# Two cross attentions of a two-layer decoder: weights loaded a stage early, scores begun after the first projection, semaphore clears moved into the next stage

## The chip, the cores and the metric

The kernel runs on one core of a Trainium2 chip. The metric is the device time of one execution in microseconds (us), lower is better. The profile is one further execution. The core's engines are called by the profile's names: PE (matrix multiply; PEld is its weight load), DVE (vector), ACT (activation), POOL (GpSimd) and SP, which here only issues DMAs, waits and clears semaphores.

## The reference, cut to what matters

```python
# x: (2, 1024, 256), ctx: (2, 77, 256); float32
x = ln(x + window_attention(x, W))                      # stage window
x = ln(x + cross_0(x, ctx, mask))                       # stage x0
x = ln(x + moe_0(x))                                    # stage m0: 8 experts, top 2
x = ln(x + slot_attention(x))                           # stages d, t, e
x = ln(x + cross_1(x, ctx, ctx))                        # stage x1
x = ln(x + moe_1(x))                                    # stage m1

# cross_0: 16 heads of 16
Q = x @ Wq + bq;  K = ctx @ Wk + bk;  V = ctx @ Wv + bv
A = softmax(Q K^T / 4 * mask + (mask - 1) * 1e10)
out = (A @ V) @ Wo + bo
# cross_1: Q, K, V from layernormed x and ctx; O = A @ V + Q
out = ln1(O) @ Wo + bo + O
```

## The kernel before, in words

The 2048 rows of x stand in SBUF as T = 16 tiles of 128 rows (`X`, 8 tiles for each batch row). The program is a chain of eight stages: `window_attention` (window), `cross_attention` layer 0 (x0), `moe` layer 0 (m0), `slot_projections` (d), `causal_attention` (t), `slot_layers` (e), `cross_attention` layer 1 (x1), `moe` layer 1 (m1). Each stage opens a block in which every engine has a queue of its own in the order in which the code writes it; semaphores (`Signal`) order the engines among each other. A block ends behind a barrier of all engines. A `Signal` made in a stage is cleared by SP after that block's end, one instruction for each semaphore, and then a second barrier (`nc.all_engine_barrier()` in `decoder`, L2789 to L2812) follows before the next stage. Counted in the code, the stages have 30 (window), 48 (x0), 20 (m0), 17 (d), 12 (t), 28 (e) and 47 (x1) such semaphores. The router of x0 and m0 has 11 more, cleared after m0's second barrier, and `Handover` another 11, cleared after t's second barrier: these hold up SP alone, not the other engines.

A cross attention has a head and a loop. The head: SP loads the biases, the context and four weights of 256 KB (`weight`, issued at L700). PE transposes x in four groups of four tiles (`turn_x(g)`, L868), DVE copies each group out (`turn_x_out(g)`, L1213/1215), PE multiplies it by Wq (`project(g)`, L878: 8 matmuls, PSUM banks 4 and 5), and ACT takes the result with its bias into `qT_all` (`project_out(g)`, L1092/1095). In x1, PE also transposes the queries back (`turn_q(g)`, L886) and ACT copies them out (`turn_q_out(g)`, L1104), and sums of the scaled Wo are made (`sum_wo`, `wo_out`). Between these, `turn_ctx`, `make_keys` (L903), `make_values` (L910) and four `place_values(u)` (L932) prepare keys and a block form of the values; DVE takes them (`turn_ctx_out`, `keys_out`, `values_out`, `place_out(u)`, L1255). POOL adds the bias `bo` to x in four groups (`add_bo`, L769). The head ends with a wait for all four `q_out` ahead of the first score.

The loop runs over tiles, each engine on another tile at step s. PE: `score(s)` (L978, 16 matmuls into banks 0 to 3), then `turn(n, r)` (L987, 10 transposes through banks 4 and 5) and `mix(n)` (L1021, 20 matmuls) of the tile n = s - 3 (x0) or s - 2 (x1). x0: DVE `mask_scores(s)` (L1309), POOL `add_less(s)` (L780), DVE `maxima(s-1)` (L1313), POOL `lower(s-1)` (L775), ACT `exps(s-2)` (L1139). x1: DVE `half_maxima(s)` (L1319), ACT `copy_scores` (L1135), POOL `lower`, ACT `exps(s-1)`. Five tiles of probabilities fit (`NM = 5`), so scores can run some tiles ahead of the mixes.

Around the cross attentions: during x0, SP clears the queues of the experts in HBM (17 MB, L2763) and, once x0's tables are made, loads the last expert's weights (2 MB, L2758). m0 waits for these weights (`weights_loaded`). In d, SP issues the same clear for layer 1 ahead of the stores of `d_part_q` (L1589), for which ACT waits at L1708.

## Time and profile before

| | |
|---|---|
| time, median of 3 runs | 1742.42 us (1741.74 to 1744.23) |
| the profiled execution, its own time | 1742.59 us |
| its span in the profile | 1740.7 us |
| mean granted PE clock | 0.928 |
| PE / PEld / DVE / ACT / POOL busy | 87% / 66% / 48% / 40% / 29% |
| x0 | from 72.3 to about 265 us |
| x1 | from 1191.8 to 1382.7 us |

The profile's times are from the start of the span. A row of the timeline gives the start, the duration, the engine and line, the operation, its tiles (out<-in) and a count; in square brackets stands how long the engine had been idle, and what released it. `SPq`, `POOLq` and so on are the queues of the engines: their rows are issues of DMAs, or waits and barriers. `experts_w`, `v_all` and `x_att` are large buffers that several tiles share, so a row's tile name is often that of the buffer.

### The profile page before, as it was taken

To read this page: it belongs to the slowest core of one execution; us is meant where nothing else is said; L and a number is where in the kernel's file an instruction comes from. 1 tells how busy PE (TensorE), PEld (TensorE's weight loads), DVE (VectorE), ACT (ScalarE), POOL (GpSimd) and SP (SyncE) were. 2 spreads that over 40 slices of the span, in tenths; PEclk is the share of its full clock that TensorE was granted. 3 is DMA by queue.
4 is the path that set the end of the run, shared out by engine and by line. 5 is a ranking of instruction groups with operands and counts; after the bars stand their busy time and mean duration, and the time that the engine had idled before them with its cause. 6 is when DMAs were issued, how large, how long until landed. Compare 5 with 4: busy or idle time off the path is not lost. (4 is left out here: it accounts for less than half of the span.)

```text
span 1740.7 us, 29028 instructions
## 1 busy us (share of the span) xinstructions
PE 1512.2 (87%) x9966; PEld 1155.0 (66%) x9966; DVE 840.0 (48%) x2045; ACT 702.4 (40%) x1129; POOL 498.5 (29%) x504
## 2 busy tenths in 40 slices
PE   7679957999998698999999698996897599999993
PEld 4458856999997574344443265664675499999992
DVE  3537862444443674776676073543456334323332
ACT  2125513333332464266666532221474231444442
POOL 4548745222222124100000011111456333122222
PEclk9879978999999798699999998998899699999997
DMA  9591124222222979022520150001000122232333
GB/s 280 201 336 65 50 98 151 38 38 37 38 38 28 334 224 148 34 38 42 67 42 3 36 242 1 1 0 33 1 2 1 67 102 81 47 50 47 48 49 109
DMA packets 101606, 141.16 MB, mean 81 GB/s; under 512 B 11133, under 2 KB 89419, under 8 KB 99147
## 3 DMA queue, kind: packets, MB, share of 16 engines
q1 hardware_dynamic: 87162, 120.59, 24.6%
q0 software_dynamic: 14304, 18.75, 6.7%
q8 instruction: 82, 1.34, 0.3%
q14 instruction: 58, 0.47, 0.1%
HBM read 73.25 MB, written 66.06 MB: 80 GB/s over the span
## 5 line engine op out<-in xcount | busy, mean ns | idle before, releaser
L2510 PE MATMUL ps<-m_rowsT,v_all 128*128 128x128 f32 x2496 | 297.2, 278 | 3.8 <-DVE m_rowsT L2622 3.8
L2510 PEld LDWEIGHTS ps<-m_rowsT,v_all 128*128 128x128 f32 x2496 | 289.3, 193 | 16.9 <-DVE m_rowsT L2626 10.1
L2520 PE MATMUL ps<-experts_w,m_hid 128*128 (+1 forms) x1064 | 245.4, 379 | 2.1 <-DVE m_out L2659 1.3
L2445 POOL DMA_INDIRECT sums<-m_out,m_rows x78 | 121.1, 1552 | 406.2 <-DVE m_out L2659 213.9
L2046 ACT ACTIVATE experts_w<-ps 128x512 f32<-128x512 f32 (+1 forms) x304 | 167.8, 574 | 134.4 <-PE ps L2008 93.7
L2520 PEld LDWEIGHTS ps<-experts_w,m_hid 128*128 128x128 f32 x1064 | 194.8, 190 | 25.4 <-issue 2.9
L2077 DVE TENSOR_REDUCE t_nm<-ps 128x1 f32<-128x1024 f32 (+7 forms) x176 | 177.5, 1028 | 70.8 <-PE ps L1977 68.9
L2565 ACT ACTIVATE v_all<-experts_w 128x2048 f32 x78 | 148.3, 1903 | 22.2 <-issue 20.4
L2644 DVE TENSOR_TENSOR m_hid<-ps,m_gate 128x512 f32<-128x512 f32 x55 | 38.0, 691 | 192.1 <-ACT m_gate L2574 191.9
L2005 PE MATMUL ps<-experts_w 98*128 98x512 bf16 (+3 forms) x384 | 114.7, 333 | 6.4 <-ACT experts_w L2046 4.3
L1976 PE MATMUL ps<-experts_w 96*128 96x512 bf16 (+3 forms) x384 | 108.5, 362 | 9.5 <-POOLq L1928 5.5
L2571 ACT ACTIVATE m_hid<-m_hid 128x1024 f32<-128x1024 f32 x39 | 41.2, 1056 | 171.9 <-DVE m_hid L2640 171.9
L2574 ACT ACTIVATE m_gate<-ps 128x512 f32<-128x512 f32 x55 | 32.8, 597 | 188.3 <-PE ps L2510 188.3
L2640 DVE TENSOR_TENSOR m_hid<-ps,m_b 128x1024 f32<-128x1024 f32 x39 | 47.8, 1225 | 108.6 <-PE ps L2510 108.6
L2005 PEld LDWEIGHTS ps<-experts_w 98*128 98x128 bf16 x384 | 36.8, 98 | 71.8 <-ACT experts_w L2046 60.1
L775 POOL TENSOR_TENSOR x_att<-x_att,x_top 128x1232 f32<-128x1232 f32 x32 | 73.4, 2292 | 37.4 <-ACT x_att L1135 35.6
L2020 PE MATMUL ps<-experts_w,t_vq 128*32 128x512 f32 (+3 forms) x768 | 81.8, 498 | 0.2 <-ACT experts_w L2046 0.2
L2234 ACT ACTIVATE e_probs<-ps,e_nmax 128x256 f32<-128x256 f32 (+1 forms) x32 | 25.4, 794 | 138.6 <-DVE e_nmax L2270 138.6
L1945 POOL COPY t_vq<-v_all 128x128 f32<-128x128 f32 x32 | 9.4, 294 | 218.3 <-PE ps L2020 214.8
L1976 PEld LDWEIGHTS ps<-experts_w 96*128 96x128 bf16 x384 | 32.7, 102 | 52.8 <-DVE t_nm L2077 33.3
L2510 PE MATMUL ps<-m_rT,experts_w 128*128 128x128 f32 x512 | 63.1, 284 | 0.0
L2510 PEld LDWEIGHTS ps<-m_rT,experts_w 128*128 128x128 f32 x512 | 61.9, 200 | 0.4
(412 smaller groups left out, 2684.8 us busy)
## 6 DMA issues: line engine op xcount, KB each, us to landing
queue_rows<-zeros SPq DMA_DIRECT2D x16, 2080.0 KB, 18.6
experts_w<-in_w_L SPq DMA_DIRECT2D x8, 2048.0 KB, 19.2
experts_w<-in_w_L SPq DMA_DIRECT2D x9, 1536.0 KB, 15.7
m_rows<-queue_rows SPq DMA_DIRECT2D x78, 130.0 KB, 2.1
experts_w<-q_parts SPq DMA_DIRECT2D x48, 128.0 KB, 4.7
experts_w<-k_parts SPq DMA_DIRECT2D x48, 128.0 KB, 7.5
v_all<-sums SPq DMA_DIRECT2D x8, 512.0 KB, 6.6
q_parts<-d_part_q SPq DMA_DIRECT2D x4, 768.0 KB, 7.5
```

The lines of the kernel that those rows point to most:

```text
L775: pool.tensor_tensor(att[:, m, :, 0:S2], att[:, m, :, 0:S2], top[:, m, :].unsqueeze(2).broadcast_to((P, H, S2)), ALU.subtract).then_inc(lo ...
L1976: last = nc.tensor.matmul(ps[:, at, off:off + hi - lo], qk[0:NR, h, t * P:w], kk[0:NR, h, lo:hi], start=True, stop=hi < w)
L2005: last = nc.tensor.matmul(ps[:, 4 + n % 2, k * w:(k + 1) * w], ks[q % SLOTS][0:NRS, h, t * P:(t + 1) * P], qs[q % SLOTS][0:NRS, h, lo:lo + w],
L2020: last = nc.tensor.matmul(ps[32 * h:32 * h + 32, 6 + half, lo:HALF], vq[q % NU][:, t, h, :], pT[:, (q * NGR + g) % NB, h, lo:HALF], start= ...
L2046: nc.scalar.activation(pT[:, (q * NGR + g) % NB, heads[0]:heads[-1] + 1, lo:HALF], ps[:, 4 + n % 2, 0:len(heads) * (HALF - lo)].rearrange( ...
L2077: nc.vector.tensor_reduce(nm[:, q % 2, heads[0]:heads[-1] + 1, t], src, AX.X, ALU.max, negate=True).then_inc(taken.sem, 1)
L2445: pool.indirect_dma_start(sums, bass.IndirectOffsetOnAxis(ap=rows[:, r % NB, :].bitcast(U32)[:, D:D + 1], axis=0), out[:, (lead + r) % 3, ...
L2510: last = nc.tensor.matmul(ps[:, 2 + 2 * m + c // 4, (c % 4) * P:(c % 4 + 1) * P], entering, row, start=(k == 0), stop=(k == DC - 1))
L2520: last = nc.tensor.matmul(ps[:, 1, 0:D], hid[:, n % 2, c * P:(c + 1) * P], leaving, start=(c == 0), stop=(c == FC - 1))
L2565: nc.scalar.activation(enterw[:, r % 2, :], W[:, bass.ds(e * WE, IN)], ACT.Copy).then_inc(weights_ready.sem, 1)
L2571: nc.scalar.activation(hid[:, m, :], hid[:, m, :], ACT.Gelu).then_inc(acted.sem, 1)
L2640: nc.vector.tensor_tensor(hid[:, m, :].rearrange("p (c q) -> p c q", c=FC), ps[:, 2 + 2 * m:4 + 2 * m, :].rearrange("p a (c q) -> p (a c) ...
```

## The change

Five things are done.

1. `Semaphores` replaces the clears at a stage's end. A semaphore is listed under the stage in which it may be cleared, and SP clears it in the queue of that next stage (`clear_former`): in x0, x1, m1 and e behind the stage's first loads, in m0 behind the first five fetches, in t behind its definitions and ahead of the loop, in d ahead of everything. The second barrier is gone; the block's own barrier stays. The last stage's semaphores are still cleared at the end.
2. The four weights of a cross attention (and for x0 the context) are loaded by SP in the stage before: in window behind the loads of x, in e behind its own loads, both ahead of the experts' early weights. The tiles `a_ra` and `a_y` of window move into `v_all` beside the context.
3. The head now ends after `project(0)` and `make_values`. `score(0)` follows at once; `project(1)` to `project(3)`, `turn_x(2)`, `turn_x(3)`, all `turn_q`, `sum_wo` and all `place_values` go into a new function `beside(s)` that PE and DVE call in steps 0 to 2 of the loop, behind `score(s)` (DVE: behind the first operation on the scores).
4. Banks: groups 2 and 3 of `turn_x` and all `turn_q` use banks 6 and 7 in place of 0 to 3, with waits for the placed values that use these banks too. `turn(0)` waits for all four `q_out`, since it shares banks 4 and 5 with the projections.
5. In x0, DVE adds `bo` to the first two groups of x ahead of the loop, and POOL to the last two in steps 2 and 3. In x1, POOL does its four `add_bo` in steps 2 to 5.

```diff
+class Semaphores:
+    def make(self, name, stages=1):
+        cx = ExitStack()
+        sem = cx.enter_context(self.nc.semaphore(name))
+        self.ended.setdefault(self.stage + stages, []).append((cx, sem))
+        return sem
+    def clear_former(self, sp):
+        for _, sem in self.ended.get(self.stage, []):
+            sp.sem_clear(sem)
+    def next_stage(self):
+        for cx, _ in self.ended.pop(self.stage, []):
+            cx.close()
+        self.stage += 1
...
 class Signal:
-        self.sem = sem if sem is not None else cx.enter_context(nc.semaphore(name))
-        if sem is None:
-            cx.callback(nc.sync.sem_clear, self.sem)
+        self.sem = sem if sem is not None else sems.make(name, stages)
...
+def load_weights(sp, weights, a, layer, signal):
+    for n, name in enumerate(WEIGHTS):
+        sp.dma_start(weights[:, n, :, :], a[f"L{layer}_xattn_{name}"].rearrange("(k p) n -> p k n", p=P)).then_inc(signal.sem, 16)
...
             load(bqk[:, 0, :], a[L + "bq"], loaded_q)
             if not first:
-                weight("Wq", loaded_q)
-            load(ctx[:, :, :], a["ctx_1024"].rearrange("b s d -> s b d"), loaded_kv)
-            if first:
-                weight("Wq", loaded_q)
-            weight("Wk", loaded_kv)
+                load(ctx[:, :, :], a["ctx_1024"].rearrange("b s d -> s b d"), loaded_kv)
             load(bqk[:, 1, :], a[L + "bk"], loaded_kv)
-            weight("Wv", loaded_kv)
...
-            weight("Wo", loaded_o)
+            sems.clear_former(sp)
             if first:
                 router.load(sp, a)
...
# POOL, x0
-                pool.wait_ge(loaded_o.sem, 16 * NO)
-                for g in range(NG):
-                    pool.wait_ge(x_turned.sem, g + 1)
-                    add_bo(g)
                 for s in range(T + 6):
                     if s < T:
                         add_less(s)
                     if 0 <= s - 1 < T:
                         lower(s - 1)
+                    if s in (2, 3):
+                        pool.wait_ge(x_turned.sem, s + 1)
+                        add_bo(s)
...
# PE
             def turn_x(g):
-                if not first:
-                    reach(pe, qt_out, g - 1)
                 reach(pe, x_out, g - 1)
+                if g >= 2:
+                    pe.wait_ge(kv_out.sem, g + 2)
...
             def turn_q(g):
                 pe.wait_ge(q_out.sem, g + 1)
+                if g < 2:
+                    pe.wait_ge(x_out.sem, g + 3)
+                else:
+                    pe.wait_ge(kv_out.sem, 7)
+                reach(pe, qt_out, g)
...
+            def beside(s):
+                if s == 0:
+                    if not first:
+                        sum_wo()
+                    project(1)
+                    place_values(0)
+                    turn_x(2)
+                    if not first:
+                        turn_q(0)
+                elif s == 1:
+                    project(2)
+                    place_values(1)
+                    turn_x(3)
+                    if not first:
+                        turn_q(1)
+                elif s == 2:
+                    project(3)
+                    place_values(2)
+                    place_values(3)
+                    if not first:
+                        turn_q(2)
+                        turn_q(3)
             turn_x(0)
             if first:
+                pe.wait_ge(weights_in.sem, 16 * (len(WEIGHTS) + 1))
                 turn_ctx()
-                turn_x(1)
+            turn_x(1)
+            if first:
                 make_keys()
-                project(0)
-                make_values()
...
+            project(0)
+            if not first:
                 turn_ctx()
-                turn_q(1)
...
                 make_keys()
...
+            make_values()
...
-            pe.wait_ge(q_out.sem, NG)
-            if not first:
-                pe.wait_ge(qt_out.sem, NG)
...
             def score(n):
+                if n == 0:
+                    pe.wait_ge(x_out.sem, 2)
+                    pe.wait_ge(kv_out.sem, 2)
+                if n % G == 0:
+                    pe.wait_ge(q_out.sem, n // G + 1)
...
             def turn(n, r):
                 if r == 0:
                     pe.wait_ge(exped.sem, n + 1)
+                    if n == 0:
+                        pe.wait_ge(q_out.sem, NG)
...
# ACT, x0: project_out(s + 1) in steps 0 to 2; x1:
+                    if s == 2:
+                        project_out(3)
+                        turn_q_out(2)
+                        turn_q_out(3)
                     for r in range(3):
...
+                    if s < 2:
+                        project_out(s + 1)
+                        turn_q_out(s)
                     if 0 <= s - 1 < T:
                         exps(s - 1)
...
# DVE, x0, ahead of the loop
+                for g in range(2):
+                    own_x = X[:, g * G:(g + 1) * G, :]
+                    nc.vector.tensor_tensor(own_x, own_x, bo[:, :].unsqueeze(1).broadcast_to((P, G, D)), ALU.add).then_inc(bo_in.sem, 1)
...
+            def beside(s):
+                if s == 0:
+                    if not first:
+                        dve.wait_ge(loaded_o.sem, 16 * NO)
+                        wo_out()
+                    dve.wait_ge(consts.sem, 1)
+                    place_out(0)
+                    turn_x_out(2)
+                elif s == 1:
+                    place_out(1)
+                    turn_x_out(3)
+                elif s == 2:
+                    place_out(2)
+                    place_out(3)
...
# decoder
-                window_attention(nc, X, ident, ps, a, spare, route0["load_early"])
-                nc.all_engine_barrier()
+                        def load_ahead(sp):
+                            load_weights(sp, weights, a, 0, weights_in)
+                            sp.dma_start(context_rows(room), a["ctx_1024"].rearrange("b s d -> s b d")).then_inc(weights_in.sem, 16)
+                            route0["load_early"](sp)
+                        window_attention(nc, sems, X, ident, ps, a, spare, room[:, CONTEXT:], load_ahead)
+                        sems.next_stage()
...
-        nc.all_engine_barrier()
+        sems.next_stage()
+        sems.clear_last()
```

## Rows read from the trace of the kernel before

**Rows 1.** The page, busy time of each engine and its share of the span

```profile
PE 1512.2 (87%) x9966; PEld 1155.0 (66%) x9966; DVE 840.0 (48%) x2045; ACT 702.4 (40%) x1129; POOL 498.5 (29%) x504
```

**Rows 2.** Timeline, last and first instructions around four ends of blocks

```profile
2.54 0.63 POOL L159 MEMSET a_xT<- 128x128 f32 x4 [0.42 <-POOLq L2780]
...
69.67 0.41 DVE L311 TENSOR_SCALAR X<-a_y,a_mv,a_rstd 128x256 f32<-128x256 f32 x1 [0.66 <-POOL a_rstd L196]
72.31 0.33 SPq L700 DMA_DIRECT2D x_bqk<-in_L_xattn_bq  x1
...
991.40 0.43 DVE L2099 TENSOR_TENSOR v_all<-ps,t_inv 128x256 f32<-128x256 f32 x1
994.24 0.40 SPq L2160 DMA_DIRECT2D e_pK<-in_L_attn_pK  x1
...
1375.53 4.04 ACT L1156 ACTIVATE X<-x_att,x_lean,x_rstd 128x256 f32<-128x256 f32 x8 [3.98 <-DVE x_lean L1410]
1382.72 0.37 SPq L354 DMA_DIRECT2D m_rwT<-in_L_ffn_router_w  x1
```

**Rows 3.** Timeline of PE, head and first tiles of x0

```profile
79.32 0.77 PE L896 MATMUL ps<-ident,v_all 77*128 77x77 f32 x4 [5.02 <-DMA x_bv<-in_L_xattn_bv]
...
83.64 4.18 PE L878 MATMUL ps<-v_all,x_Wq 128*128 128x512 f32 x8
...
90.26 3.60 PE L878 MATMUL ps<-v_all,x_Wq 128*128 128x512 f32 x8
...
102.27 5.18 PE L878 MATMUL ps<-v_all,x_Wq 128*128 128x512 f32 x8 [2.18 <-DVE v_all L1213]
107.29 1.28 PE L932 MATMUL ps<-experts_w,x_place 77*128 77x128 f32 x10
...
113.94 1.41 PE L978 MATMUL ps<-x_keys,experts_w 32*128 32x154 f32 x16
...
126.04 2.49 PE L987 MATMUL ps<-ident,x_att 128*128 128x128 f32 x10 [1.51 <-ACT x_att L1139]
...
149.43 1.09 PE L987 MATMUL ps<-ident,x_att 128*128 128x128 f32 x8
```

**Rows 4.** Timeline of DVE, and one row of POOL, in x0

```profile
90.65 1.28 DVE L1213 COPY v_all<-ps 128x512 f32<-128x512 f32 x2
...
114.05 0.82 DVE L1255 TENSOR_TENSOR experts_w<-ps,x_owner 128x640 f32<-128x640 f32 x1 [2.32 <-PE ps L932]
...
115.49 1.51 DVE L1309 TENSOR_TENSOR x_att<-ps,experts_w 128x616 f32<-128x616 f32 x2 [0.20 <-PE ps L978]
...
119.95 1.43 DVE L1313 TENSOR_REDUCE x_top<-x_att 128x16 f32<-128x1232 f32 x1
...
94.81 2.35 POOL L769 TENSOR_TENSOR X<-X,x_bo 128x1024 f32<-128x1024 f32 x1 [1.88 <-PE ps L868]
```

**Rows 5.** Groups of instructions by form, x0's loop, POOL (busy, mean ns, idle before)

```profile
L780 POOL TENSOR_TENSOR x_att<-x_att,experts_w 128x1232 f32<-128x1232 f32 x16 | 41.8, 2609 | 32.0 <-DVE x_att L1309 32.0
L775 POOL TENSOR_TENSOR x_att<-x_att,x_top 128x1232 f32<-128x1232 f32 x16 | 37.0, 2315 | 0.9 <-DVE x_top L1313 0.9
```

**Rows 6.** Timeline of PE, head and first tiles of x1

```profile
1199.21 6.24 PE L878 MATMUL ps<-experts_w,x_Wq 128*128 128x512 f32 x8 [3.67 <-DVE experts_w L1215]
...
1239.23 1.41 PE L978 MATMUL ps<-x_keys,experts_w 32*128 32x154 f32 x16
...
1254.40 1.10 PE L987 MATMUL ps<-ident,x_att 128*128 128x128 f32 x8
```

**Rows 7.** Stretch of x1's head: length, busy time of PE, PEld, DVE, ACT, POOL, then PE clock and DMA

```profile
1205.00:1239.20 34.20, 27.08 (x142) 18.65 (x140) 9.53 (x18) 9.91 (x24) 9.27 (x4) 0.99 0.00 0
```

**Rows 8.** Timeline, start of m0

```profile
269.62 3.71 ACT L2565 ACTIVATE v_all<-experts_w 128x2048 f32 x2 [19.59 <-issue]
...
272.34 5.55 PE L2510 MATMUL ps<-m_rowsT,v_all 128*128 128x128 f32 x32 [1.96 <-DVE m_rowsT L2622]
```

**Rows 9.** Timeline of ACT in d, behind the clear of the queues

```profile
632.87 0.60 ACT L1708 ACTIVATE d_part_q<-ps 128x512 bf16<-128x512 f32 x1 [2.24 <-DMA q_parts<-d_part_q]
```

More of the change, by code:

```diff
@@ L833, in _ @@
                 power(var, 1, cmv, crstd, S2, slice(0, B)).then_inc(rs.sem, 1)
-                pool.wait_ge(wo_ready.sem, 1)
-                pool.drain()
-                for g in range(NG):
-                    add_bo(g)
                 for s in range(T + 4):
@@ L935, in _ @@
             turn_x(0)
             if first:
+                pe.wait_ge(weights_in.sem, 16 * (len(WEIGHTS) + 1))
                 turn_ctx()
-                turn_x(1)
+            turn_x(1)
+            if first:
                 make_keys()
-                project(0)
-                make_values()
-                for g in range(1, NG):
-                    if g + 1 < NG:
-                        turn_x(g + 1)
-                    project(g)
-                    if g >= 2:
-                        place_values(g - 2)
@@ L948, in _ @@
-                place_values(2)
-                place_values(3)
-            else:
-                turn_x(1)
-                project(0)
-                turn_q(0)
-                turn_x(2)
-                project(1)
+            project(0)
+            if not first:
                 turn_ctx()
-                turn_q(1)
-                turn_x(3)
                 make_keys()
-                project(2)
-                make_values()
-                turn_q(2)
-                sum_wo()
-                project(3)
-                place_values(0)
-                turn_q(3)
-                for u in range(1, 4):
-                    place_values(u)
@@ L1016, in mix @@
                     pe.wait_ge(kv_out.sem, 7)
+                    if not first:
+                        pe.wait_ge(qt_out.sem, NG)
                 for r in range(3):
@@ L1050, in _ @@
                     score(s)
+                beside(s)
                 if first and s == T:
@@ new lines, in decoder @@
+                    sems.next_stage()
+                    hand = Handover(sems)
+                    moe(nc, sems, XE, W, v_all, ident, ps, a, scratch, route0, 0, router=made[0], moments=moments, spread=spread, hand=hand)
+                    sems.next_stage()
+                slot_projections(nc, sems, XE, ident, ps, scratch, v_all, spare, W[:, 0:EARLY], spread, zeros, route1["clear"], hand)
+                sems.next_stage()
+            causal_attention(nc, sems, ident, ps, scratch, v_all, v_all, spare, W[:, 0:EARLY], hand)
@@ new lines, in decoder, with load_ahead @@
+            sems.next_stage()
+        with nc.sbuf_tensor("x1_weights", [P, len(WEIGHTS), DC, D], F32) as weights:
+            weights_in = Signal(sems, "x1_weights_in", stages=2)
+            def load_ahead(sp):
+                load_weights(sp, weights, a, 1, weights_in)
+                route1["load_early"](sp)
+            slot_layers(nc, sems, XE, ident, ps, a, v_all, spare, load_ahead)
+            sems.next_stage()
+            cross_attention(nc, sems, weights, weights_in, X, ident, ps, a, spare, 1, xn=v_all)
+            sems.next_stage()
@@ L2815, in features @@
+        moe(nc, sems, XE, W, v_all, ident, ps, a, scratch, route1, 1, result=out)
+        sems.next_stage()
+        sems.clear_last()
 def features(v):
```

151 lines of the change are left out of this document (76 added, 75 removed).

## Prediction

> **What bounds the kernel now.** I read the page first [rows 1]: PE is busy for 87% of the span, every other engine for at most half. No engine can be relieved by a change of order alone, so what can be gained is PE's idle time at the ends of stages and in the heads of the two cross attentions. I then read the timeline around each end of a block, then PE's timeline through the heads, then the other engines' rows for what PE waits for, and last the granted clock by stretches.
>
> In x0 the reader is to see three times, all from the stage's start at 72.31 [rows 2, 3]: PE's second piece of work starts only at 7.0, held for 5.02 by a DMA; the first score comes at 41.6; the transposes of tile 0 at 53.7, those of tile 4 at 77.1. Between tile 0 and tile 4 the step is (149.43 - 126.04) / 4 = 5.85. From there PE is without gaps, so what counts for x0 is when tile 4's transposes start. In x1 the start is 1191.85: first score at 47.4, tile 1's transposes at 62.6 [rows 6]. There PE is busy for 27.08 of 34.20 at clock 0.99 [rows 7], the work is the same afterwards, and so less is to be had.
>
> **The ends of stages.** The first block, before window, has no clears and no second barrier: 0.42 from POOL's last instruction to the next [rows 2]. The end of window (30 clears) takes 72.31 - 70.08 = 2.23, that of x1 (47 clears) 1382.72 - 1379.57 = 3.15. The 17 clears between them cost 0.92, or 0.054 each; 30 of them are 1.62, and 0.61 is left for two barriers, so about 0.2 for the second. What the change leaves should be the 0.42.
>
> - window to x0: 2.23 - 0.42 = 1.8.
> - x0 to m0: 48 clears and a barrier, 2.8, would be freed, but ACT's copy of the first expert's weights starts at 269.62 behind the last weights' DMA, which is issued from x0's tables and not from the stage's start. Half of its 3.71 must pass before PE may start: 271.5, against 272.34 now [rows 8]. Gain 0.8, and I take 0.7 since m0's first fetches now share the queues with that load.
> - m0 to d: 20 clears and a barrier, 1.3. But in d SP now makes 31 clears ahead of the 17 MB clear, and the store of `d_part_q` behind it already holds ACT for 2.24 [rows 9]. These DMAs run back to back, so their end doesn't move: ACT will wait for 3.5. PE had 0.66 to spare there (ACT's result at 634.19, the matmuls at 634.85). So 1.3 - 0.65 = 0.6.
> - d to t: 17 clears and a barrier, 1.1.
> - t to e: SP issues at 994.24 what PE waits for, 2.41 behind DVE's last end (the 12 clears, the barrier and Handover's 11 clears): 2.41 - 0.42 = 2.0.
> - e to x1: 28 clears and a barrier, 1.7.
> - x1 to m1: 3.15 - 0.42 = 2.7.
> - the end: a barrier less, 0.2.
>
> Sum 10.8. The moved clears (at most 48 x 0.054 = 2.6) stand in SP's queue behind loads; queued behind them are x0's router loads and the 17 MB clear, needed over 100 us later, and m0's sixth fetch, which waits for a finished tile anyway. If each end gave its clears only, without the barriers, the sum would be 9.
>
> **x0's head**, from the stage's start, at full clock once PE is warm; durations from [rows 3 to 5], each hand-over 0.05. The weights are there, so PE goes on without the 5.02: x's group 0, the context, group 1 until 4.3 (at half clock), keys until 6.5. The first copy of x waits only for the small bias and ends at 3.6. Project(0) takes 4.2 until 10.6, the values 1.9 until 12.4, score(0) until 13.1. PE: project(1) 3.6 until 16.7, place_values(0) 1.3 until 17.9. DVE: values 13.1, the two additions of `bo`, the router's constants 0.5, then mask_scores(0) 1.5. The additions (128x1024 on DVE) have no row: 0.82 for 640 elements makes 1.3 by elements, POOL's 2.35 is the bound above, the 0.82 that below; 1.3 is nearest. Mask_scores(0) then ends at 17.7, just under the cover of PE; at 2.35 each it would add 2.
>
> From there PE and DVE hand to and fro, as groups 2 and 3 and the placed values share banks 6 and 7: place_out(0) 18.8, turn_x(2) 19.9, its copy 21.2, project(2) 24.8, place_values(1) 26.1, out 26.9, turn_x(3) 28.0, copy 29.3, project(3) 32.9, place_values(2) 34.2, out 35.0, place_values(3) 36.3, out 37.1. Maxima(1) is queued behind this on DVE: 38.5. POOL waits for it and is next the late one: lower 2.3, add_bo 2.4, add_less 2.6, lower 2.3, add_bo 2.4, add_less 2.6, lower 2.3, that is 16.9 until 55.4; exps(3) 1.25 until 56.7. Tile 3's transposes start there, tile 4's one step of 5.85 later, at 62.6. Before: 77.1. Gain 14.5. If POOL held nobody up, tile 4 would start four steps behind 37.2, at 60.6 (gain 16.5); with POOL's additions and two falls of the clock (1.6 each, 5.18 against 3.60) it is 9.
>
> **x1's head** in the same way. The bias lands at about 3.6 without Wq ahead of it, copies until 6.7, project(0) 5.2 to 11.4 at half clock (6.24, [rows 6]), context 12.0, keys 14.1, values 15.9, score(0) 16.7 (before 47.4), sum_wo 18.4, project(1) 22.0, place_values(0) 23.2, out 24.1, turn_x(2) 25.2, copy 26.8, turn_q(0) 27.9, score(1) 28.6, project(2) 32.1, place_values(1) 33.3, out 34.2, turn_x(3) 35.3, copy 36.8, turn_q(1) 37.9, score(2) 38.6, project(3) 42.1, place_values(2) 43.3, out 44.2, place_values(3) 45.6, out 46.5, turn_q(2) 47.6, its copy 48.8, turn_q(3) 50.0, copy 51.2. ACT's turn_out(0) stands behind that copy, interleaved with copy_scores(2), so mix(0) ends at 55.3 and tile 1 starts at 56.0. Before: 62.6. Gain 6.5. The scores come 31 us earlier and nearly all of that is lost again, since tile 0's transposes still wait for all projections: what is gained is the overlap with the first scores and PE's idle 3.67 at the start. Bounds: 9 if project(0) runs at full clock, 2 if the clock falls at one of the two idle times of 1.6 that this order makes.
>
> The early loads cost nothing: 1.2 MB in window and 1 MB in e, behind all that those stages wait for, in stages of 70 and 198 us.
>
> **Sum.** 10.8 + 14.5 + 6.5 = 31.8. The profiled execution took 1742.59, 0.2 from the median of 1742.42: 1742.6 - 31.8 = 1710.8.
>
> **The clock.** PE ran through x1's head at 0.99 of the full 2.4 GHz [rows 7] with idle times of up to 1.36 between its groups; behind x0's idle 2.18 a projection took 5.18 against 3.60 [rows 3], so for a while it had the lower level, 1.2 GHz. The new idle times (0.7 to 1.1 in x0, 0.9 to 1.7 in x1) lie between. The Trainium skill ("TensorE: Matmul & The Clock Gate", the section on psum-queue depth-cycling) says that short idles between groups of matmuls, as PE cycles through PSUM banks, can make the clock oscillate; by that rule these chains would not stay warm, which is the last rival. Of the rows, 34 us of x1 speak against it and one place in x0 for it.
>
> **Rivals.**
> - A. The clock falls in x1's chain and stays low until the loop: two projections 2.6 each, three placings 0.95 each, four groups of transposes 0.9 each, 11.7 together. x1 is then 5 slower than before, and the whole 1722.5. Its idle times of 1.7 exceed the 1.36 that held. Chance 0.13.
> - B. The ends don't shrink: something else, a drain or the arrival of the slowest engine, fills the place of clears and barrier. Against it stands the even 0.054 per clear. 1710.8 + 9 = 1720. Chance 0.09.
> - C. x0's POOL chain grows, as POOL's operations or DVE's additions run longer beside each other: at 2.35 per DVE addition and 2.8 per add_less, 3 more on the path, and a clock fall of 1.6: 1715.5. Chance 0.14.
> - D. Slower: PE stays at half clock from the first score through tile 3 in both stages. Price: x0 projections 7.9, placings 3.8, transposes 1.8, four tiles 7.6, 21; x1 the same and keys, values, sums and query transposes 8.6, 30; together 51, 1762. It decides from 63% of that work at half clock. Chance 0.04.
> - The forecast, both heads shorter and all ends: 1711, own range 1706 to 1716. Chance 0.57. The remaining 0.03 lies below.
>
> The range from 1705 to 1722 leaves out D, half of A and the lowest. Within 0.2% (3.5 us, about what a measurement of this kernel can tell from no change) needs 28 of the 31.8 to be lost, 0.02. Faster 0.94, slower 0.04.
>
> **What would show it.** Each block's end at about 0.4 and no SP row of clears ahead of loads; first scores 12 to 14 (x0) and 16 to 18 (x1) behind the stage's start; x0's tile 4 at 60 to 65; x1's tile 1 at 53 to 59; m0 starting 0.7 earlier relative to x0's tables; ACT's wait in d at 3 to 4. Wrong are the forecasts if the clock is 0.5 in the new chains, if POOL's rows between the first two lowers are longer than given, or if a load other than the weights holds x0's start.

## The result, and the profile after

The changed kernel took 1722.46 us (median of 4 runs, 1713.10 to 1725.30), the kernel before 1742.08 beside it: a ratio of 0.987, 95% interval 0.985 to 0.989 (the quotient of the two medians is 0.989). It is 19.6 us faster by the medians; 31.8 were forecast, and 1722.46 lies at the upper edge of the range of 1705 to 1722. The runs of the changed kernel lie 12 us apart, those of the kernel before 3 (in later sessions 12 as well), so one profile may not stand for the others. The same kernel was timed twice more, in other sessions: 1713.77 (ratio 0.983, 0.981 to 0.985) and 1715.56 (0.985, 0.984 to 0.987), both inside the forecast's own range of 1706 to 1716. The median over all its 14 runs is 1715.1, some 28 us below the kernel before.

The profiled execution took 1721.7, with a span of 1720.5. First the page, busy time of each engine; against [rows 1] PE, PEld and ACT are within 2 us. DVE has 7.3 more: 2.4 are two additions that POOL did before, and 4.0 are one operation that lasted longer, told below:

```profile
PE 1510.4 (88%) x9966; PEld 1155.9 (67%) x9966; DVE 847.3 (49%) x2047; ACT 701.8 (41%) x1129; POOL 493.6 (29%) x502
```

The ends of the stages, timeline of the changed kernel (window to x0, t to e, x1 to m1; compare [rows 2]):

```profile
69.52 0.41 DVE L339 TENSOR_SCALAR X<-v_all,a_mv,a_rstd 128x256 f32<-128x256 f32 x1 [0.66 <-POOL a_rstd L224]
70.21 0.33 SPq L748 DMA_DIRECT2D x_bqk<-in_L_xattn_bq  x1
...
980.93 0.42 DVE L2171 TENSOR_TENSOR v_all<-ps,t_inv 128x256 f32<-128x256 f32 x1
981.70 0.40 SPq L2232 DMA_DIRECT2D e_pK<-in_L_attn_pK  x1
...
1358.64 4.04 ACT L1208 ACTIVATE X<-x_att,x_lean,x_rstd 128x256 f32<-128x256 f32 x8 [3.99 <-DVE x_lean L1478]
1362.93 0.38 SPq L382 DMA_DIRECT2D m_rwT<-in_L_ffn_router_w  x1
```

From the last end to SP's first row it is now 0.28, 0.35 and 0.25, where it was 2.23, 2.41 and 3.15.

PE in x0's head and first tiles (compare [rows 3]; the stage starts at 70.21):

```profile
75.42 3.60 PE L918 MATMUL ps<-v_all,x_weights 128*128 128x512 f32 x8
78.86 1.89 PE L954 MATMUL ps<-x_weights,x_ctxT 128*77 128x256 f32 x8
80.67 0.81 PE L1029 MATMUL ps<-x_keys,experts_w 32*128 32x154 f32 x16
...
87.31 1.07 PE L908 MATMUL ps<-ident,X 128*128 128x128 f32 x8 [1.08 <-DVE experts_w L1313]
...
125.69 1.09 PE L1040 MATMUL ps<-ident,x_att 128*128 128x128 f32 x8 [0.46 <-ACT x_att L1191]
...
135.72 2.31 PE L1040 MATMUL ps<-ident,x_att 128*128 128x128 f32 x10
143.04 1.09 PE L1040 MATMUL ps<-ident,x_att 128*128 128x128 f32 x8
```

The wait of 5.02 for a DMA is gone, the first score comes 10.5 after the start (41.6 before), and tile 3's transposes at 55.5 (71.3 before). But from tile 3 to tile 4 (135.72) it takes 10.0, where a step of 5.85 was forecast, and tile 4's ten transposes run at half clock: 2.31 for them, and 7.3 to tile 5. The reason stands in the timelines of DVE and POOL at that place:

```profile
127.38 1.43 DVE L1381 TENSOR_REDUCE x_top<-x_att 128x16 f32<-128x1232 f32 x1
129.48 4.68 DVE L1434 TENSOR_SCALAR X<-x_y,moments,x_yrstd 128x256 f32<-128x256 f32 x1 [0.68 <-POOL x_yrstd L825]
134.08 0.41 DVE L1424 TENSOR_TENSOR x_y<-ps,X 128x256 f32<-128x256 f32 x1
...
126.67 2.26 POOL L816 TENSOR_TENSOR x_att<-x_att,x_top 128x1232 f32<-128x1232 f32 x1
128.89 0.55 POOL L825 TENSOR_TENSOR x_yrstd<-moments,x_half 128x1 f32<-128x1 f32 x1
129.42 2.37 POOL L821 TENSOR_TENSOR x_att<-x_att,experts_w 128x1232 f32<-128x1232 f32 x1
131.75 2.25 POOL L816 TENSOR_TENSOR x_att<-x_att,x_top 128x1232 f32<-128x1232 f32 x1
```

Look at the second row. The norm of tile 0 takes 4.68 us for 256 elements a partition, where the same operation takes 0.40 at 206.92, with nothing of POOL's beside it. POOL began `add_less` 0.06 us before it, and the norm is over 0.16 after POOL's second operation. DVE, stuck, writes x_y late, and PE idles 3.99 before `turn_o`. In the trace of before this norm was held too, but for 0.3 only, since POOL's operation beside it was nearly over. First POOL's operation and the norm in the timeline of before, then the undisturbed norm in that of the changed kernel:

```profile
145.30 2.39 POOL L780 TENSOR_TENSOR x_att<-x_att,experts_w 128x1232 f32<-128x1232 f32 x1 [0.71 <-DVE x_att L1309]
...
147.14 0.70 DVE L1366 TENSOR_SCALAR X<-x_y,moments,x_yrstd 128x256 f32<-128x256 f32 x1
...
206.92 0.40 DVE L1434 TENSOR_SCALAR X<-x_y,moments,x_yrstd 128x256 f32<-128x256 f32 x1
```

POOL seems to hold something that the norm needs. The sharpest sign is where the norm ends: in the 14 profiles of this case, every norm of x0's tiles 0 and 1 that overlaps with an operation of POOL (26 of 28) ends 0.14 to 0.16 after the end of one. Not every operation of DVE is held so: x_y (L1424, `ps` and X) took 0.42 at 123.52, inside POOL's operation of 122.09 to 124.35. The Trainium skill ("SBUF — State Buffer", the section on who interferes with whom) has the rule: a `tensor_scalar` in the mode with two ports shares a pair of ports with GpSimd, and whoever issues first keeps it for the whole instruction while the other blocks fully. The trace agrees in that the later one, 0.06 behind, stood until POOL's operation was over. That it then stood through POOL's next operation as well goes beyond that rule; in three other profiles below the norm got in between the two.

x1's head, timeline of PE, the first profile of the changed kernel (start at 1176.80; compare [rows 6]):

```profile
1182.07 3.67 PE L918 MATMUL ps<-experts_w,x_weights 128*128 128x512 f32 x8 [1.75 <-DVE experts_w L1273]
...
1190.56 0.81 PE L1029 MATMUL ps<-x_keys,experts_w 32*128 32x154 f32 x16
...
1201.70 1.94 PE L931 MATMUL ps<-ident,experts_w 128*128 128x128 f32 x8 [1.71 <-DVE experts_w L1273]
1203.57 1.41 PE L1029 MATMUL ps<-x_keys,experts_w 32*128 32x154 f32 x16
...
1235.76 1.09 PE L1040 MATMUL ps<-ident,x_att 128*128 128x128 f32 x8
```

The transposes of q at 1201.70 take 1.94 and the second score 1.41, against 1.06 and 0.81 at full clock. The clock fell behind the idle 1.71, and twice more before tile 0. The same stretches as windows (length, then busy time of PE, PEld, DVE, ACT, POOL, then clock and DMA), from the first score to tile 0's transposes and around the first fall:

```profile
1190.56:1230.34 39.78, 31.04 (x169) 21.54 (x169) 12.71 (x19) 11.32 (x23) 4.54 (x2) 0.84 0.00 1
...
1200.70:1208.20 7.50, 6.50 (x29) 4.11 (x30) 2.36 (x4) 2.59 (x6) 0.77 (x1) 0.54 0.01 2
```

m0's start, timeline of the changed kernel (compare [rows 8]):

```profile
257.60 3.71 ACT L2641 ACTIVATE v_all<-experts_w 128x2048 f32 x2 [20.23 <-DMA experts_w<-in_w_L]
...
260.28 6.39 PE L2586 MATMUL ps<-m_rowsT,v_all 128*128 128x128 f32 x32 [1.66 <-DVE m_rowsT L2698]
...
268.74 5.47 PE L2586 MATMUL ps<-m_rowsT,v_all 128*128 128x128 f32 x32 [1.85 <-DVE m_rowsT L2698]
...
277.72 3.73 PE L2586 MATMUL ps<-m_rowsT,v_all 128*128 128x128 f32 x32
```

The last weights are issued at 248.68 and ACT goes on 8.92 later (before, 261.34 and 269.62: 8.28). And the first two experts take 6.39 and 5.47 where they took 5.55 and 3.84 (3.73 at full clock): the clock is at its upper level only from the third on. At last ACT in d, which answers to [rows 9]:

```profile
623.41 0.60 ACT L1779 ACTIVATE d_part_q<-ps 128x512 bf16<-128x512 f32 x1 [3.54 <-DMA q_parts<-d_part_q]
```

### The profile page after: what moved, and what is told of

It is laid out like the page before. It is cut to its first block and busy times, and to the rows that moved or that the text cites. A ratio compares the mean times of both kernels' runs of the same rounds, so it can differ in the third digit from the quotient of the medians.

```text
span 1720.5 us, 28958 instructions
## 1 busy us (share of the span) xinstructions
PE 1510.4 (88%) x9966; PEld 1155.9 (67%) x9966; DVE 847.3 (49%) x2047; ACT 701.8 (41%) x1129; POOL 493.6 (29%) x502
## 5 line engine op out<-in xcount | busy, mean ns | idle before, releaser
L2118 ACT ACTIVATE experts_w<-ps 128x512 f32<-128x512 f32 (+1 forms) x304 | 167.7, 574 | 134.0 <-PE ps L2080 93.3
L2641 ACT ACTIVATE v_all<-experts_w 128x2048 f32 x78 | 148.3, 1903 | 22.6 <-DMA experts_w<-in_w_L 20.2
## 6 DMA issues: line engine op xcount, KB each, us to landing
experts_w<-in_w_L SPq DMA_DIRECT2D x8, 2048.0 KB, 14.1
```

The source lines that it names most:

```text
L2118: nc.scalar.activation(pT[:, (q * NGR + g) % NB, heads[0]:heads[-1] + 1, lo:HALF], ps[:, 4 + n % 2, 0:len(heads) * (HALF - lo)].rearrange( ...
L2641: nc.scalar.activation(enterw[:, r % 2, :], W[:, bass.ds(e * WE, IN)], ACT.Copy).then_inc(weights_ready.sem, 1)
```

## The experiments

Each kernel was timed in four to six executions. The time of each stands beside the kernel before in the same session, which had medians of 1744.06 (first four), 1744.62 (next four) and 1743.49 (last four).

**again.** The changed kernel, unaltered.

> The changed kernel once more, unaltered, to see which of its losses repeat. Its first profile lost against the forecast 3.9 us in x0's head, 2.5 in m0's first two experts, 2.9 in x1's head and 1.7 in x1's tail. Theory (a collision of DVE and POOL that the order makes, and a clock that falls by chance): the norm of tile 0 in x0 takes 4 to 5 us again and tile 5's transposes come again 72.8 us after the stage's start, while the half-clock stretches in m0's first experts, x1's head and x1's tail lie elsewhere or are missing, and the times spread over 8 to 12 us (1713 to 1725). Rival (all four are fixed by the order): the second profile has the same four losses, each within 0.3 us.

1713.77 (1712.17 to 1717.09); the profile's span was 1711.5. The norm was again 4.67 long and tile 5 came at 72.5. m0's third expert came 14.65 after its first, not 17.44. x1's tile 1 came at 55.8, not 59.0, and x1 took 183.06 from its first row to m1's, not 186.13. Here project(0) of x1 ran at half clock (6.44) and everything from there to tile 1 at full. First PE's timeline, then a window over the same chain:

```profile
1176.16 6.44 PE L918 MATMUL ps<-experts_w,x_weights 128*128 128x512 f32 x8 [2.15 <-DVE experts_w L1273]
...
1197.86 1.06 PE L931 MATMUL ps<-ident,experts_w 128*128 128x128 f32 x8 [1.72 <-DVE experts_w L1273]
1198.85 0.81 PE L1029 MATMUL ps<-x_keys,experts_w 32*128 32x154 f32 x16
```

```profile
1190.00:1221.00 31.00, 22.25 (x141) 14.89 (x140) 10.02 (x14) 9.94 (x21) 4.51 (x2) 1.00 0.00 1
```

There is the same idle 1.72 before the same transposes, and a clock of 1.00. So two of the four losses are gone. Two stayed: the collision, and the tail of x1, where tiles 14 and 15 are again 11.0 apart (9.35 before). Of the 9.0 between the two spans, 3.1 lie in x1, 2.8 in m0's first experts, 2.0 in x0 and 1.3 in the window stage, which no theory had.

**ends_back.** Each stage's semaphores are cleared at its end.

```diff
     def clear_former(self, sp):
-        for _, sem in self.ended.get(self.stage, []):
-            sp.sem_clear(sem)
+        return
     def next_stage(self):
-        for cx, _ in self.ended.pop(self.stage, []):
-            cx.close()
         self.stage += 1
+        for cx, sem in reversed(self.ended.pop(self.stage, [])):
+            self.nc.sync.sem_clear(sem)
+            cx.close()
```

> The changed kernel with the semaphores cleared at each stage's end again. Theory: the prediction's 10.8 us for seven ends is right, so this takes 10 to 12 us more than the changed kernel, about 1733. Rival A (the ends' gain is hidden behind transfers, the last weights in m0's start and the storing of q_parts in d): 4 to 6 us more, about 1728. Rival B (the clears cost more than the rows showed, as all engines wait at a second barrier too): over 14 us more.

1726.47 (1724.16 to 1729.64), 12.7 above `again` in the same session: over the 10 to 12 expected, but neither the 4 to 6 of Rival A nor over 14. In x1's end the clears now lie on SP alone (timeline):

```profile
1363.16 0.11 POOL L2513 MEMSET m_half<- 128x16 f32 x1 [3.31 <-POOLq L620]
...
1365.89 0.38 SPq L382 DMA_DIRECT2D m_rwT<-in_L_ffn_router_w  x1
```

The other engines go on at 1363.16, and only SP is 2.7 late, with the loads that they wait for next. At the ends of window and e SP is 1.7 and 1.6 late in the same way. So this kernel undoes the clears, not the second barrier, and the 12.7 are no pure price of the ends: of the 11.4 between its span and that of `again`, about 9 lie at the ends and in the stages between them, and 3.3 in x1 itself, of which its head has 1.4 (tile 1 at 57.2 instead of 55.8). Two executions of the unaltered kernel differ there by 3.1. The run bears out the size of the forecast's 10.8, not the figure.

**bo_dve.** In x0, the additions of bo to groups 2 and 3 on DVE.

```diff
                     if 0 <= s - 1 < T:
                         lower(s - 1)
-                    if s in (2, 3):
-                        pool.wait_ge(x_turned.sem, s + 1)
-                        add_bo(s)
...
                         maxima(s - 1)
+                    if s in (1, 2):
+                        own_x = X[:, (s + 1) * G:(s + 2) * G, :]
+                        dve.wait_ge(x_turned.sem, s + 2)
+                        nc.vector.tensor_tensor(own_x, own_x, bo[:, :].unsqueeze(1).broadcast_to((P, G, D)), ALU.add).then_inc(bo_in.sem, 1)
```

> The changed kernel with x0's additions of bo to groups 2 and 3 moved from POOL to DVE, after the maxima of steps 1 and 2. Theory (POOL is continuously busy from 107.4 to 134.0 us and the norm of tile 0 collides with what it has queued): POOL loses 4.7 us of work in the chain, tile 0's norm falls to 0.4 to 1.2 us, and tile 5's transposes come 5 to 8 us earlier than the 72.8 after the stage's start; the time falls by 5 to 8, to about 1715. Rival (the norm's 4.68 us are an accident of that run, and DVE's chain is as long as POOL's): tile 5 comes 1 to 3 us earlier and the norm is short in the unaltered kernel too.

1714.74 (1711.52 to 1715.58): no lower than `again`. The 5 to 8 that were expected of the time didn't come. In x0 tile 5 moved as expected, though the norm still took 1.85 (0.4 to 1.2 expected): it began 0.68 behind POOL's operation instead of 0.11. Tile 4 came at 59.3, tile 5 at 65.6 (6.9 earlier), the last weights 171.02 after the start (176.51). But this profile's m0 had the slow start again (17.46), and t and e were each 1.5 longer than in `again`. A gain of 5.5 in one stage can thus be invisible in one comparison.

**x0_order_back.** In x0 the loop's `beside(0)` to `beside(2)` run ahead of the first scores, on PE and DVE, and ACT's `project_out(1)` to `(3)` with them; the weights stay early.

```diff
             make_values()
+            if first:
+                for s in range(3):
+                    beside(s)
...
                     score(s)
-                beside(s)
+                if not first:
+                    beside(s)
```

> The changed kernel with x0's projections, transposes and placements of groups 1 to 3 ahead of the first scores again (the weights still come a stage early, the clears stay, x1 is as changed). Theory (of the 11.6 us that x0's head gained, the earlier weights gave 3 to 5, the order the rest): tile 5's transposes come 6 to 9 us later than with the change, the time rises by 6 to 9. Rival (the collision took what the order gave, and the weights gave the gain): tile 5 comes within 3 us, the time within 3 us.

1734.72 (1725.55 to 1735.95), 21 above `again`. Tile 5 came at 85.2, 12.7 later and thus more than expected; the norm again took 4.68. 85.2 is even later than the 83.4 of the kernel before, which had no early weights. By this one profile that is what the earlier weights gave and the two additions in POOL's chain and the collision took. The 21 us are not all x0's: of the 22.0 between the spans x0 has 14.4, and 3.1 and 2.7 are x1 and m0 in their slow variants. Beside the first profile, which had the same variants, the span is 13.0 longer, 12.4 of it in x0.

**x1_fill.** Matmuls of no use in the idle gaps of x1's chain (their output goes where nobody reads).

```diff
                     place_values(0)
+                    fill(7, 3, copied, 2)
                     turn_x(2)
+                    fill(11, 3, copied, 2)
                     if not first:
                         turn_q(0)
```

(the same at step 1, and at step 2 six and nine ahead of `turn_q(2)` and `turn_q(3)`; `fill(times, bank, signal, value)` waits and transposes `ident` that many times)

> The changed kernel with matmuls of no use (128x128 transposes, 51 in all) in the idle gaps of TensorE between x1's steps 0, 1 and 2, so that it idles less there. Theory (the granted clock falls in x1's new chain in some executions, which puts tile 1's transposes at 59.0 after the stage's start where they could be at 55.8): tile 1 at 54.5 to 56.5, x1 183 us to m1's first row in the profile, a time of about 1714. Rival (x1's head is as long at full clock, its length is set by the waits of DVE and ACT, and the fillers only come on top): tile 1 at 59 to 62.

1715.52 (1710.63 to 1718.62); tile 1 at 55.8, x1 183.08. But this execution began x1 with project(0) at half clock, as `again` did, where the clock held without fillers too. Alone it shows only that the fillers cost nothing. Its x0 had the norm at 2.46 and tile 5 at 69.3, its m0 the slow start (17.84).

**m0_fill.** 30 such transposes ahead of m0's first rows.

```diff
             if first:
+                for _ in range(30):
+                    nc.tensor.transpose(ps[:, 7, 0:P], ident[:, :], ident[:, :])
                 weights_loaded(pe)
```

> The changed kernel with 30 transposes of 128x128 of no use on TensorE at the start of m0, where it idles some 8 us until the last weights have landed. Theory (m0's first two experts run at half clock because TensorE idled 16 us before; that costs 2.5 us in some executions and nothing in others): the first expert's 32 matmuls take 3.7 us and the second's 3.7, the first row of the third expert comes 14.7 after that of the first, and the times lie at the lower end of the changed kernel's (1712 to 1715). Rival (another thing, such as the weights still landing, slows the first experts): 17.4 as before.

1717.70 (1715.96 to 1721.53). A miss, though the second expert runs fast (timeline of PE):

```profile
249.59 6.39 PE L2601 MATMUL ps<-ident 128*128 128x128 f32 x30 [7.55 <-PEq L620]
259.99 0.66 PE L2568 MATMUL ps<-ident,m_rows 128*128 128x128 f32 x2 [4.01 <-DMA m_rows<-queue_rows]
262.21 5.56 PE L2586 MATMUL ps<-m_rowsT,v_all 128*128 128x128 f32 x32 [1.55 <-DVE m_rowsT L2700]
269.84 3.84 PE L2586 MATMUL ps<-m_rowsT,v_all 128*128 128x128 f32 x32 [1.85 <-DVE m_rowsT L2700]
```

First to third expert took 14.98, but `again`, without fillers, had 14.65, so the fillers aren't shown to be the reason. They ran at half clock for most of their 6.39, and behind the idle 4.01 the granted clock was 0.50. The first expert began 13.40 after the last weights' issue instead of 11.60 to 11.95: the weights landed 9.9 after their issue and the first rows later too. That takes back most of the 2.5.

**x1_order_back.** The edit of x0_order_back for x1 (`if not first:`), with ACT's `turn_q_out` too.

> The changed kernel with x1's projections, transposes and placements of groups 1 to 3 ahead of the first scores again (early weights, clears and x0 as changed). Theory (the order gives 2 to 7 us in x1, as POOL and DVE have their three steps ahead of tile 0's transposes done beside the projections): tile 1's transposes come 58 to 62 us after the stage's start, the time is 2 to 6 above the changed kernel's. Rival (TensorE's own work in the head, 37 us, sets the end in either order): within 2 us.

1728.90 (1726.98 to 1732.52), some 13 above the changed kernel (1715.1 over all its runs; x1_fill, in the same session, 1715.52). Tile 1 came at 64.9, x1 took 194.78: 8.7 to 11.7 more than in the changed kernel's profiles. Beside the profiles whose project(0) ran at full clock as here (first profile and norm_first: 186.13 and 187.69) it is 7.1 to 8.7, and tile 1 is 5.9 to 6.1 later. The order in x1 is worth more than I expected of it, and the clock was not at its full level in the old order with early weights either (0.87 through the head).

**all_three.** bo_dve, m0_fill and x1_fill together.

> The changed kernel with all three edits: x0's additions of groups 2 and 3 on DVE, 30 transposes of no use at m0's start, 51 in x1's head. Theory: 5.5 from x0 (lastly measured at the last weights' issue), up to 2.5 in m0 and up to 3 in x1 where the clock would have been low: about 1707 to 1710. Rival (what is gained in x0 is lost to the wait for the last weights and rows in m0, so that only the time of landing counts): 1712 or more.

1710.77 (1709.47 to 1713.83), 4.8 below x1_fill in the same session and just above the 1707 to 1710 expected. In this execution project(0) of x1 ran at full clock, as in the first profile, where three falls followed. With fillers in the gaps none did (window from the first score to tile 0's transposes):

```profile
1184.10:1218.70 34.60, 31.43 (x220) 23.15 (x220) 12.70 (x19) 11.33 (x23) 4.53 (x2) 1.00 0.00 0
```

From the first score to tile 0's transposes that is 34.6 instead of 39.8, and tile 1 comes at 53.9 instead of 59.0: the comparison that x1_fill could not give. It is one profile; the four profiles with project(0) at full clock and no fillers (first profile, norm_first, m0_fill, x0_order_back) have tile 1 at 58.8 to 59.0.

**again_2.** The changed kernel once more.

> The changed kernel a third time, unaltered, beside the three below. Theory (the time has steps, each from one place where an execution takes the long or the short way: the norm of tile 0 in x0 at 4.7 or 2.5 us, tile 5 then at 72.5 or 69.3 after the start; m0's first to third expert 17.4 or 14.7; x1's tile 1 at 59.0 or 55.8, m1 then 186.1 or 183.1 after x1's start): the profile shows each of the three at one of its two values, and the median lies between 1712 and 1723. Rival (a drift of the whole chip): stages without such a place, m1 above all, differ in length by 1 us or more between executions.

1715.56 (1713.69 to 1722.40). The norm took 2.47 this time, and tile 4 came at 63.0, tile 5 at 69.3 (timelines of DVE and POOL):

```profile
129.63 2.47 DVE L1434 TENSOR_SCALAR X<-x_y,moments,x_yrstd 128x256 f32<-128x256 f32 x1 [0.35 <-POOL x_yrstd L825]
...
129.57 2.38 POOL L821 TENSOR_TENSOR x_att<-x_att,experts_w 128x1232 f32<-128x1232 f32 x1
131.92 2.31 POOL L816 TENSOR_TENSOR x_att<-x_att,x_top 128x1232 f32<-128x1232 f32 x1
```

Here it got through between POOL's two operations; in the first profile it waited for both. m0 from first to third expert 14.64, x1 183.10. m1's length stays at 357.55 to 357.57 in all three profiles, so no drift of the chip shows. PE idled 1.77 behind this norm and tile 4's transposes ran at full clock (1.10), as in x1_fill, but in ends_back they took 2.03 behind the same 1.77; behind the 3.95 to 3.99 of the six profiles with the long norm they took 2.25 to 2.50.

**norm_first.** POOL waits for tile 0's norm.

```diff
                     if 0 <= s - 5 < T:
                         power_y(s - 5)
+                    if s == 5:
+                        pool.wait_ge(normed.sem, 1)
```

> The changed kernel, except that POOL waits for DVE's norm of tile 0 before it goes on to its next addition (one wait, at step 5). Theory (the norm lasts 4.7 us because POOL's two queued operations run beside it from its first moment; alone it is done in 0.4 to 0.7): the norm of tile 0 takes at most 0.7, tile 4's transposes come at 62 to 63 instead of 65.5, tile 5's at 69.0 to 69.6 instead of 72.5, the time falls by 2 to 3.5. Rival (the norm is long for another reason, or POOL, made to wait, is as late): the norm stays over 2 us, or tile 5 stays at 72 and more.

Timelines of DVE (two rows) and POOL (two rows):

```profile
129.29 0.41 DVE L1436 TENSOR_SCALAR X<-x_y,moments,x_yrstd 128x256 f32<-128x256 f32 x1 [0.67 <-POOL x_yrstd L825]
...
134.94 2.90 DVE L1436 TENSOR_SCALAR X<-x_y,moments,x_yrstd 128x256 f32<-128x256 f32 x1
...
129.78 2.38 POOL L821 TENSOR_TENSOR x_att<-x_att,experts_w 128x1232 f32<-128x1232 f32 x1 [0.53 <-DVE X L1436]
134.86 2.82 POOL L821 TENSOR_TENSOR x_att<-x_att,experts_w 128x1232 f32<-128x1232 f32 x1
```

With one wait the norm takes 0.41 instead of 4.68, tile 4 comes at 61.2 instead of 65.5, tile 5 at 69.5. The cause of the long norm is shown. But the collision moves on: tile 1's norm begins 0.08 behind POOL's next operation and takes 2.90. PE idles 1.78 behind it, tile 5's transposes run at half clock (2.49), and tile 6 comes at 76.9 (79.3 in the first profile, 75.8 in again_2). The time was 1718.00 (1713.97 to 1719.15), not below again_2, where 2 to 3.5 less were expected: its profile had both the slow start of m0 and the slow x1, and the 2 to 4 us in x0 don't show.

**best.** bo_dve, norm_first and x1_fill together.

> The changed kernel with x0's additions of groups 2 and 3 on DVE, the wait of POOL for tile 0's norm, and the 51 transposes of no use in x1's head; nothing in m0, where they delayed the rows' landing by 1.7. Theory: tile 5 of x0 at 64 to 65.5, x1's tile 1 at 54 to 56; 1707 to 1712. Rival (the stages' gains are lost behind the last weights in m0's start): as the kernel with all three edits, 1710.8, or more.

1706.28 (1705.48 to 1708.97), ratio 0.979 (0.978 to 0.981): 9.3 below again_2 in the same session, lower than expected, and all its runs lie below all those of the changed kernel. Tile 5 of x0 came at 66.0, the last weights 169.72 after the start, 6.9 earlier than in again_2; that is most of the 8.4 between the two spans. The fillers in x1 had nothing to save here, as project(0) ran at half clock (6.46): tile 1 at 55.8 as in again_2. And tile 1's norm in x0 was now the one held, for 2.67.

**weights_late.** The four weights (and x0's context) loaded at each cross attention's start; x0's `turn_ctx` and x1's `project(0)` wait for all.

```diff
-                            load_weights(sp, weights, a, 0, weights_in)
...
             load(bqk[:, 0, :], a[L + "bq"], loaded_q)
+            if first:
+                load(ctx[:, :, :], a["ctx_1024"].rearrange("b s d -> s b d"), weights_in)
+            load_weights(sp, weights, a, layer, weights_in)
```

> The changed kernel with the four weights of each cross attention (and x0's context) loaded at its own start again; the new order and the clears stay. The first projection waits here for all four. Theory (before, TensorE waited 5.0 us in x0 and 3.7 in x1 for the weights in the heads; with four loads on one wait it is 5 to 8 each): both heads 4 to 8 longer, 8 to 14 us in all, about 1724. Rival (the loads are hidden, as POOL's chain in x0 and the copies in x1 set the head's length anyway): under 4 us.

1726.23 (1722.17 to 1728.54), 10.7 above again_2. PE waited 4.68 (x0) and 4.89 (x1) for the last of the four; tile 5 of x0 came at 79.0, 6.5 later than in `again`, whose norm was as long, and x1's tile 1 at 58.9, 3.1 later than where project(0) ran at half clock too.

The profiles side by side (us; tiles from their stage's first row):

| | norm of tile 0 | x0 tile 4, 5 | x0 start to last weights | m0, 1st to 3rd expert | x1 tile 1 | x1 to m1 |
|---|---|---|---|---|---|---|
| before | 0.70 | 77.1, 83.4 | 189.03 | 14.97 | 62.6 | 190.88 |
| changed, first profile | 4.68 | 65.5, 72.8 | 178.47 | 17.44 | 59.0 | 186.13 |
| again | 4.67 | 65.5, 72.5 | 176.51 | 14.65 | 55.8 | 183.06 |
| again_2 | 2.47 | 63.0, 69.3 | 176.58 | 14.64 | 55.8 | 183.10 |
| bo_dve | 1.85 | 59.3, 65.6 | 171.02 | 17.46 | 55.9 | 183.12 |
| norm_first | 0.41 | 61.2, 69.5 | 174.38 | 17.45 | 58.8 | 187.69 |
| all_three | 1.21 | 59.5, 65.8 | 171.17 | 15.16 | 53.9 | 182.17 |
| best | 0.41 | 58.2, 66.0 | 169.72 | 14.74 | 55.8 | 182.67 |

## Why the prediction was right or wrong

The direction and most parts were right; 1710.8 was 11.7 us too low for the first session and 3 to 5 for the other two. By its own steps:

- **The ends, 10.8: right, but for x0 to m0.** Window to x0 gave 1.95 by the rows (1.8), t to e 2.06 (2.0), e to x1 1.82 (1.7), x1 to m1 2.90 (2.7), m1 was 0.4 shorter (0.2); from m0's end to t's first matmul 1.49 to 1.67 (0.6 + 1.1). ACT's wait in d was 3.54 (3.5) in the first profile, but 4.82 and 4.67 in the other two. What was argued held in all three: the wait ends 67.5 to 67.7 behind SP's first load of `sums` in m0, as before (67.4). ends_back, with all the clears put back, lost 12.7, some 9 of it at the ends. Rival B falls.
- **x0 to m0, a gain of 0.7: wrong sign.** From the last weights' issue to the first expert it is 11.60 to 11.95, where it was 11.00. The bound was named, the landing of the weights, but the landing itself moved from 8.28 to between 8.92 and 9.35. I had allowed 0.1 for it, because m0's first fetches now share the queues with that load (SP issues them 1.8 behind it, 4.8 before). That reason isn't borne out: in ends_back SP issues them 4.6 behind it, and the weights still land after 8.87. Why they land later stays open.
- **x0's head up to tile 3: right**, 55.5 against 56.7, the DVE additions 1.2 each against 1.3. The first score came at 10.5, before the 12 to 14 given as a sign, since keys and project(0) already ran at full clock (1.38 and 3.60 instead of 2.2 and 4.2); of those 2.6 us 1.2 are left at tile 3. The step that failed is "tile 4's one step of 5.85 later, at 62.6". It came at 65.5 twice and 63.0 once. A steady step was taken from a kernel in which POOL had no backlog when the first norm came; here POOL works without a pause from 107.4 to 134.0 and the norm collides with it, for 2.1 to 4.3, and behind the longer stall PE is at half clock for the next tile. Rival C had the right engines and 3 us, but gave them to longer operations before tile 3. Tile 5 gained 10.6 to 14.1, the whole stage 10.6 to 12.5, for 14.5.
- **x1's head, tile 1 at 56.0: right in two profiles (55.8), 3 off in the first (59.0).** The forecast had project(0) at half clock, as it was in those two; at full clock it gave a gain of 9, tile 1 at 53.6. That is what the first profile had at project(0), and all_three, where the clock held, came at 53.9. Rival A came in part: three short falls. From the first score to tile 0's transposes they cost 5.2 (39.8 against 34.6 in `again`) and not 11.7, since the clock recovered each time; project(0) at full clock had given 2.1 at the first score (13.8 against 15.9), so some 3 are left. The rule of the Trainium skill ("TensorE: Matmul & The Clock Gate", the section on psum-queue depth-cycling) that was cited for it is borne out by the first profile and not by the second, with the same idle times.
- **m0's first two experts** had no term. They take 2.5 to 2.8 us more in some executions. The trace of before has the fast variant, at 5.55 and 3.84, in which the clock rises within the first expert. Why it rises one expert later in some executions is not shown: PE's idle time before them is 16.06 in the slow first profile and 16.20 in the fast `again`.

Summed for the first profile, forecast minus measured gain: x0 3.9, x0 to m0 1.3, m0's clock 2.5, x1 with its tail 4.4 (forecast 6.5 + 2.7, measured 4.75), together 12.1; all the rest gave 0.5 more than forecast. That makes the 11.6 by which the span's gain, 20.2, missed 31.8. In x1's tail 1.7 go with one more short fall of the clock: tile 14's mix takes 4.00 for 2.48. It is there in all three profiles of the changed kernel, and not in best. What stays open is why the first session had mostly the slow variants (1722) and the other two mostly the fast ones (1714, 1716): most of the parts that vary are shown (the window stage, with 1.7 between profiles, and t and e, with 1.5 and 2.7, vary too and weren't followed), what chooses between them is not.

## What to carry to other kernels

When work moves off the head of a stage into its first steps, list for every engine what it has queued at each step, not only on the critical chain. An engine without a pause is not just late, it can, as POOL here, block its neighbour: find the first operation of DVE that can fall beside a backlog of POOL. A steady step measured elsewhere does not hold until the backlog is gone. And where runs of a kernel lie 12 us apart, take a second profile before explaining the first: two of its four losses were not there.

## What the runs showed of the hardware

- A DVE `tensor_scalar` of 128x256 took 0.40 alone, 2.45 to 2.47 behind one operation of POOL and 4.67 to 4.69 behind two; it began 0.06 to 0.11 behind POOL's in all nine of these profiles (three of the middle kind, six of the long). It always ended 0.14 to 0.16 after an operation of POOL. Waiting once on POOL's side brought it to 0.41, and the next tile's norm then took 2.90 (2.67 in best).
- x1 lost the full clock in the gaps of 1.7 where its first projection had run at full clock (3.67; tile 1 at 58.8 to 59.0 in four profiles), and kept it through the same gaps where that had run at half clock (6.44 to 6.49; 55.8 to 55.9 in three): no exception among the seven, and 57.2 where it had run partly at half clock (5.37, ends_back). But no run sets how it is entered. With fillers in the gaps and a first projection at full clock the granted clock was 1.00 (53.9, one profile).
- Thirty matmuls of no use beside a 2 MB load went with a landing 9.9 and 10.0 us after its issue in the two kernels that had them, against 8.8 to 9.35 in the other eleven changed kernels' profiles, and with a first expert at 13.3 and 13.4 against 11.60 to 11.95 in the changed kernel; why is open.
